# The norm of the third layer and its first router tokens, made tile by tile inside the last two attention sequences of the second layer

**Trace summary.** The page is one execution under the profiler, slowest core; times in us unless marked ns, Lnnn a source line. Parts: engine busy times, 40 slices in busy tenths (PEclk is TensorE's granted clock), DMA queues, the critical chain, the costliest instruction groups (busy, mean ns, idle before and its releaser), DMA issues.

```text
span 822.5 us, 12782 instructions
## 1 busy us (share of the span) xinstructions
PE 726.9 (88%) x4449; PEld 447.0 (54%) x4449; DVE 429.3 (52%) x1115; ACT 314.4 (38%) x643; POOL 216.7 (26%) x253
## 2 busy tenths in 40 slices
PE   5999899797899999999999997978999989719993
PEld 2544577343344444454677663646777736518882
DVE  1677354345322020443578832736666667727883
ACT  4342333523553332312566665442232355302220
POOL 0177000573600000002000001451222234744552
PEclk9999999999999999999999999988999999859996
DMA  9970200128937140103256106776675210112324
GB/s 348 423 178 26 65 13 27 55 48 104 305 88 133 33 77 20 32 20 68 39 87 106 16 3 284 235 197 105 117 140 114 45 52 17 53 51 62 83 66 159
DMA packets 83693, 84.16 MB, mean 102 GB/s; under 512 B 8321, under 2 KB 77978, under 8 KB 82736
## 3 DMA queue, kind: packets, MB, share of 16 engines
q1 hardware_dynamic: 77936, 73.40, 34.1%
q0 software_dynamic: 5696, 9.96, 5.7%
HBM read 52.99 MB, written 31.91 MB: 103 GB/s over the span
## 4 chain that ended last, share of the span: by engine, by line
PE 66%; DMA 9%; ACT 7%; DVE 6%; issue 5%; SPq 4%; POOL 3%; DVEq 0%; POOLq 0%; ACTq 0%
PE ps L1726 13%; DMA work<-xg 5%; PE ps L1019 3%; PE ps L1368 3%; POOL xg L881 3%; SPq L2356 3%; PE ps L1034 3%; PE ps L1035 3%; PE ps L1835 2%; PE ps L1131 2%; PE ps L1145 2%; PE ps L1133 2%; PE ps L1762 2%; PE ps L1810 2%; PE ps L1791 2%
## 5 line engine op out<-in xcount | busy, mean ns | idle before, releaser
L1726 PE MATMUL ps<-work,wb 128*128 128x512 f32 x256 | 112.3, 593 | 0.0
L1726 PEld LDWEIGHTS ps<-work,wb 128*128 128x128 f32 x256 | 47.7, 190 | 55.9 <-issue 55.8
L867 POOL DMA_INDIRECT xg<-work,slots x48 | 51.7, 1077 | 58.8 <-DVE work L676 35.5
L1951 ACT ACTIVATE work<-ps,cols 128x512 f32<-128x512 f32 x32 | 22.0, 686 | 94.3 <-PE ps L1726 94.3
L2602 ACT ACTIVATE work<-ps,work 128x128 f32<-128x128 f32 x96 | 27.4, 368 | 77.0 <-PE ps L2459 77.0
L892 POOL DMA_INDIRECT work<-yg,slots x32 | 32.8, 1024 | 80.5 <-DMA yg<-work 71.0
L1353 POOL DMA_INDIRECT yg<-work x39 | 38.1, 977 | 37.8 <-DVE work L1430 21.5
L2692 DVE TENSOR_TENSOR work<-ps,wb 128x512 f32<-128x512 f32 x64 | 41.9, 682 | 11.7 <-PE ps L2482 11.5
L1368 PE MATMUL ps<-work 128*128 128x128 f32 x312 | 44.8, 288 | 2.4 <-DVE work L1414 2.0
L1986 ACT ACTIVATE work<-ps 128x1024 f32<-128x1024 f32 x32 | 32.7, 1022 | 34.5 <-PE ps L1810 34.4
L2983 POOL MEMSET work<- 11x4096 bf16 x1 | 3.5, 3504 | 159.3 <-ACT work L1515 159.3
(11 more groups left out here) (386 smaller groups left out, 1635.4 us busy)
## 6 DMA issues: line engine op xcount, KB each, us to landing
wa<-in_w SPq DMA_DIRECT2D x1, 7680.0 KB, 21.9
xg<-work SPq DMA_DIRECT2D x3, 2145.0 KB, 15.9
wa<-in_w SPq DMA_DIRECT2D x1, 6144.0 KB, 18.6
work<-parts_k SPq DMA_DIRECT2D x30, 192.0 KB
work<-parts_r SPq DMA_DIRECT2D x24, 192.0 KB
wa<-parts_q SPq DMA_DIRECT2D x18, 192.0 KB
wa<-parts_k SPq DMA_DIRECT2D x18, 192.0 KB
parts_k<-work SPq DMA_DIRECT2D x24, 128.0 KB, 2.4
```

The costliest lines, as they stand in the source:

```text
L867: eng.indirect_dma_start(xg[L], bass.IndirectOffsetOnAxis(ap=slots[:, k, t:t + 1], axis=0), rows, None, bounds_check=SLOTS[L] - 1, oob_is_ ...
L1726: mm = eng.matmul(bank(H_BANK[o]), tern[nm][:, k * 512 + o * P:k * 512 + (o + 1) * P], src[k], start=(k == 0), stop=(k == 3))
```

**Starting point.**

| what | value |
|---|---|
| time, median of 3 runs | 831.89 us (830.59 to 832.25) |
| time of the profiled execution | 824.48 us |
| its span | 822.5 us |
| PE busy | 726.9 us (88%) |
| DVE busy | 429.3 us (52%) |
| ACT busy | 314.4 us (38%) |
| POOL busy | 216.7 us (26%) |
| granted TensorE clock, mean | 0.955 of full speed |

**Reference program.**

```python
x = x + _L0_attn_ref(xn, ...) + _L0_ffn_ref(xn, ...)
xn = _layernorm(x, axis=-1)
x = x + _L1_attn_ref(xn, ...) + _L1_ffn_ref(xn, ...)
xn = _layernorm(x, axis=-1)
x = x + _L2_attn_ref(xn, ...) + _L2_ffn_ref(xn, ...)
...
def _layernorm(x, axis=-1, eps=1e-05):
    m = jnp.mean(x, axis=axis, keepdims=True)
    v = jnp.var(x, axis=axis, keepdims=True)
    return (x - m) / jnp.sqrt(v + eps)
...
# L1 attention: 16 heads of 8, causal, softmax; then the output projection
y = y.transpose(0, 2, 1, 3).reshape(Bx, Tx, C)
return jnp.einsum('btc,cd->btd', y, W_proj) + b_proj
...
# L2: r, k, v, g from xn and the token before it; the FFN sends each token to one of 8 experts
xr = x @ wg_red.T
logits = xr @ wg_unit.T
gates = jax.nn.softmax(logits, axis=1)
indices_s = jnp.argmax(gates, axis=1)
```

**Modification.** The norm stage of the third layer as a stage of its own, and the two meetings around it, are taken out. Its steps for tiles 0 and 1 stand in rounds 6 and 7 of the attention, those of tile 2 in round 8, and those of tile 3 behind the last output projection, each behind the residual sum of its tile. The router's token blocks of groups 0 to 3 (three blocks each) are made in round 8 and behind it, those of groups 4 and 5 after the first r projection. The norm uses other banks of PSUM and other places of `work`, and its waits are on single steps instead of a meeting. The load of `w23` waits for the last weighted values instead of the meeting, and the table of exponentials that ACT loads before the attention is the one that has the logarithm too.

```diff
@@ -165,11 +165,12 @@
 
         for L in range(4):
-            steps(f"ln{L}_pe", ["cen0", "cen1", "var0", "cen2", "var1", "cen3", "var2", "var3"], 1,
-                  f"ln{L-1}_pe" if L else None)
+            steps(f"ln{L}_pe", ["cen0", "cen1", "var0", "cen2", "var1", "cen3", "var2", "var3"] if L != 2 else
+                  [f"{w}{i}" for i in range(NT) for w in ("cen", "var")], 1, f"ln{L-1}_pe" if L else None)
             steps(f"ln{L}_dve", [f"normed{i}" for i in range(NT)], 1, f"ln{L-1}_dve" if L else None)
             steps(f"ln{L}_act", ["sq0", "sq1", "log0", "rstd0", "sq2", "log1", "rstd1", "sq3", "log2", "rstd2",
-                                 "log3", "rstd3"], 1, f"ln{L-1}_act" if L else None)
+                                 "log3", "rstd3"] if L != 2 else
+                  [f"{w}{i}" for i in range(NT) for w in ("sq", "log", "rstd")], 1, f"ln{L-1}_act" if L else None)
 
 
@@ -526,7 +527,7 @@
             return range(a, min(a + 3, HALF * (g // 3 + 1)))
 
-        TOKEN_BANK = {0: [0, 1, 2, 3, 4, 5], 2: [0, 1, 2, 3, 4, 5], 3: [4, 5, 2, 0, 6, 1]}
+        TOKEN_BANK = {0: [0, 1, 2, 3, 4, 5], 2: [1, 2, 3, 4, 0, 5], 3: [4, 5, 2, 0, 6, 1]}
         COUNT3_BANK = 7
 
@@ -537,13 +538,15 @@
 
         def r_pe_tokens(L, eng, gs):
-            st, dv = s[f"r{L}_pe"], s["ln3_dve"]
+            st, dv = s[f"r{L}_pe"], s[f"ln{L}_dve"]
 
             at = COL_AT[f"ident{L}"][0]
             rw = cols[:, at:at + TW]
             for g in gs:
-                if L == 3:
+                if L:
                     eng.wait_ge(dv.sem, dv.at(f"normed{group(L, g)[-1] // 4}"))
+                if L == 2 and g < 2:
+                    eng.wait_ge(dv.sem, dv.at("normed1"))
                 for n, t in enumerate(group(L, g)):
                     mm = eng.matmul(ps[:, TOKEN_BANK[L][g], n * TW:(n + 1) * TW], xn[:, t * P:(t + 1) * P], rw,
@@ -560,9 +563,9 @@
                .then_inc(st.sem, 1)
 
-        def r_act(L, eng):
+        def r_act(L, eng, gs=range(6)):
             st, dv, pe = s[f"r{L}_act"], s[f"r{L}_dve"], s[f"r{L}_pe"]
-            for g in range(6):
+            for g in gs:
                 k, a = len(group(L, g)), group(L, g)[0]
 
...
@@ -620,6 +623,14 @@
         COUNT_BANK = 5
 
+        def r_logits(L, eng, g):
+
+            st, pe = s[f"r{L}_dve"], s[f"r{L}_pe"]
+            k = len(group(L, g))
+            eng.wait_ge(pe.sem, pe.at(f"t{g}"))
+            v = ps[:, TOKEN_BANK[L][g], 0:k * TW].rearrange("p (t c) -> p t c", c=TW)
+            eng.tensor_copy(R["lg"][:, 3 * g:3 * g + k, :], v[:, :, P:TW]).then_inc(st.sem, 1)
+
         def r_dve(L, eng):
             st, pe, ac = s[f"r{L}_dve"], s[f"r{L}_pe"], s[f"r{L}_act"]
@@ -634,11 +645,8 @@
 
             for g in range(6):
-                k = len(group(L, g))
-                eng.wait_ge(pe.sem, pe.at(f"t{g}"))
-                v = ps[:, g, 0:k * TW].rearrange("p (t c) -> p t c", c=TW)
-                eng.tensor_copy(R["lg"][:, 3 * g:3 * g + k, :], v[:, :, P:TW])\
-                   .then_inc(st.sem, 1)
+                if L == 0 or g >= 4:
+                    r_logits(L, eng, g)
                 n[0] += 1
             eng.wait_ge(st.sem, st.at("x5"))
@@ -1693,6 +1701,8 @@
         steps("g1_act", g1_act_names)
         steps("g1_dve", g1_dve_names)
+        CEN2_BANK, VAR2_BANK = [0, 1, 3, 5], [2, 2, 4, 0]
+        ln2_rs, ln2_sq = work[:, 8192:10240], work[:, 10240:12288]
         H_BANK = [7, 4, 5, 6]
         D_BANK = [3, 3, 3, 7]
@@ -1878,11 +1888,34 @@
 
                 eng.wait_ge(ac.sem, ac.at(f"y{2 * i + 1}"))
-                if i < 3:
+                if i < 2:
                     eng.wait_ge(dv.sem, dv.at(f"m{B - 1}_3_{i}"))
+                elif i == 2:
+                    eng.wait_ge(la.sem, la.at("log1"))
                 else:
-                    eng.wait_ge(dv.sem, dv.at("x0"))
+                    eng.wait_ge(ld.sem, ld.at("normed0"))
                 eng.matmul(bank(i % 3), mat("p1"), tile(y1, i), start=True, stop=True).then_inc(st.sem, 1)
+
+            ln, la, ld = s["ln2_pe"], s["ln2_act"], s["ln2_dve"]
+
+            def centred2(i):
+
+                eng.wait_ge(dv.sem, dv.at(f"x{i}"))
+                if i == 2:
+                    eng.wait_ge(ac.sem, ac.at(f"e{B - 1}_3"))
+                elif i == 3:
+                    eng.wait_ge(ac.sem, ac.at(f"f{B - 1}_3"))
+                eng.matmul(bank(CEN2_BANK[i]), tab("less"), tile(x, i), start=True, stop=True).then_inc(ln.sem, 1)
+
+            def var2(i):
+
+                eng.wait_ge(la.sem, la.at(f"sq{i}"))
+                if i == 0:
+                    eng.wait_ge(dv.sem, dv.at(f"m{B - 1}_3_2"))
+                elif i == 1:
+                    eng.wait_ge(la.sem, la.at("log0"))
+                eng.matmul(bank(VAR2_BANK[i]), tab("ones_d"), tile(ln2_sq, i), start=True, stop=True)\
+                   .then_inc(ln.sem, 1)
 
             eng.wait_ge(ld_w1, 16)
@@ -1922,7 +1955,24 @@
                     if (b, u) in OUT_AT:
                         out_project(OUT_AT[b, u])
-            meet("pe", eng)
+                    if (b, u) == (B - 2, 2):
+                        centred2(0)
+                    if (b, u) == (B - 1, 0):
+                        var2(0)
+                        centred2(1)
+                    if (b, u) == (B - 1, 1):
+                        var2(1)
+                    if (b, u) == (B, 0):
+                        centred2(2)
+                    if (b, u) == (B, 1):
+                        var2(2)
+                        r_pe_tokens(2, eng, [0])
+                    if (b, u) == (B, 2):
+                        r_pe_tokens(2, eng, [1])
+            r_pe_tokens(2, eng, [2])
+            centred2(3)
+            r_pe_tokens(2, eng, [3])
+            var2(3)
 
         def l1_act(eng):
@@ -1976,7 +2026,23 @@
                             max_row(0)
                     p1_part(eng, i, 2)
-            eng.preload_act_table(ACT.Exp)
+            ln, lp = s["ln2_act"], s["ln2_pe"]
+
+            def square2(i):
+
+                eng.wait_ge(lp.sem, lp.at(f"cen{i}"))
+                eng.activation(tile(ln2_sq, i), bank(CEN2_BANK[i]), ACT.Square).then_inc(ln.sem, 1)
+
+            def rstd2(i):
+
+                eng.wait_ge(lp.sem, lp.at(f"var{i}"))
+                eng.activation(tile(ln2_rs, i), bank(VAR2_BANK[i]), ACT.Ln, bias=eps_ap(EPS_LN), scale=DOWN)\
+                   .then_inc(ln.sem, 1)
+                eng.wait_ge(ln.sem, ln.at(f"log{i}"))
+                eng.activation(tile(ln2_rs, i), tile(ln2_rs, i), ACT.Exp, bias=epst[:, 4:5], scale=-0.5)\
+                   .then_inc(ln.sem, 1)
+
+            eng.preload_act_table_set("natural_log_exp_and_others")
             for b in range(B + 1):
                 for u in range(4):
@@ -2000,7 +2066,22 @@
                         eng.activation(y1[:, (b - 1) * SEQ:b * SEQ], ps[:, 7, 0:SEQ], ACT.Identity, bias=col("bv"))\
                            .then_inc(st.sem, 1)
-            meet("act", eng)
+                    if (b, u) == (B - 2, 3):
+                        square2(0)
+                    if (b, u) == (B - 1, 0):
+                        rstd2(0)
+                    if (b, u) == (B - 1, 1):
+                        square2(1)
+                    if (b, u) == (B - 1, 2):
+                        rstd2(1)
+                    if (b, u) == (B, 0):
+                        square2(2)
+                    if (b, u) == (B, 1):
+                        rstd2(2)
+            r_act(2, eng, range(0, 3))
+            square2(3)
+            r_act(2, eng, range(3, 4))
+            rstd2(3)
 
         def l1_dve(eng):
@@ -2054,6 +2135,13 @@
                 eng.wait_ge(st.sem, st.at(f"n1_{b}"))
                 eng.tensor_tensor(parts[:, 64:96], nrest, parts[:, 32:64], ALU.subtract).then_inc(st.sem, 1)
+
+            ln, la = s["ln2_dve"], s["ln2_act"]
+
+            def normed2(i):
+
+                eng.wait_ge(la.sem, la.at(f"rstd{i}"))
+                eng.tensor_tensor(tile(xn, i), bank(CEN2_BANK[i]), tile(ln2_rs, i), ALU.mult).then_inc(ln.sem, 1)
 
             for i in range(NT + 1):
@@ -2089,11 +2177,22 @@
                                           ALU.mult).then_inc(st.sem, 1)
                     t2_dve(eng, b, u)
+                    if (b, u) == (B - 1, 1):
+                        normed2(0)
+                    if (b, u) == (B - 1, 3):
+                        normed2(1)
+                    if (b, u) == (B, 1):
+                        normed2(2)
+                    if (b, u) == (B, 2):
+                        for g in range(2):
+                            r_logits(2, eng, g)
                     if (b, u) in OUT_AT:
                         attended(OUT_AT[b, u])
                 if b + 2 < B:
                     split(b + 2)
-            meet("dve", eng)
+            for g in range(2, 4):
+                r_logits(2, eng, g)
+            normed2(3)
 
         def c1_pool(eng):
@@ -2221,9 +2320,10 @@
```

(28 more changed lines are left out.)

**Outcome.** The edit saved 1.2% of the run time.

The changed kernel takes 822.07 us (median of 4, 816.35 to 823.40) against 832.07 us for the kernel before (median of 4, 830.59 to 833.31): a ratio of 0.9884, 95% interval [0.9854, 0.9914], or 7 to 12 us less. The forecast was 828.1 us in a range from 825.0 to 831.5, so the gain is more than twice as large as forecast.

What follows compares the result with a forecast made beforehand. The tensor engine first, then latency, was taken to bound the time where the change acts. The terms 5.3 + 4.3 - 4.6 - 1.2 gave a gain of 3.8 us, so 828.1 us, range 825.0 to 831.5.

Steps and rivals of the forecast that it cites:

- The chain: From the attention of the last sequences to the counts matmul: moving norm and tokens saves 3.8 us in sum.
- The last residual sum: Four matmul pairs moved into full PE cost 4.6 us, the third tile's rstd and tokens before the last projection 1.2 more.
- Its tile's norm: Behind the last residual sum only the last tile's chain stays: 5.0 us where 10.35 stood, a gain of 5.3.
- Tokens and choice of expert: Behind the last tile, four of sixteen tokens (1.0 us) and expert choice (2.1): 3.1 us for 7.4, gain 4.3.
- the price of the stretch before: Last residual sum to counts in the kernel before: norm priced at 10.35 us, all tokens at 3.94 us.
- The strongest way to the other side: Attention loop: squares and roots delay exponentials, PE waits 2.2 us per tile, earlier stores queue; near 834.5 us; slower 0.07.
- That the gain would be carried on: Behind the counts: scatter, stores and packing were expected to move up with the counts and PE.

**Why the prediction was wrong.**

The main cause of the measured gain is that PE no longer stands half empty between the last weighted values of the second layer and the router of the third, so that TensorE's granted clock no longer falls to half there. That is worth 4.8 us [2.7, 6.9], measured by the kernel before with 21 matmuls that nobody reads (idle matmuls) put into the gaps there and nothing else changed (ratio 0.9942). The shorter chain, which the prediction was about, is worth 3.2 us in the traces, so by these estimates it is the smaller part, though the interval of the other reaches below it. Together 8.0 us, within the interval of the measured gain: 8.9 us by the ratio 0.9893 [0.9857, 0.9929], and 7 to 12 us in the first comparison, of four executions each.

The executions as a whole agree. A straight line through 47 of the kernel before gives 7.1 us less for each 0.01 of mean granted clock, and the changed kernel's median clock is 0.006 higher. Compared at equal clock, with such a line for each set of rounds, the changed kernel keeps 2.1 us of its gain (give or take 1.7) and the kernel with the idle matmuls 1.1 (give or take 1.7). These are estimates: the first is of the size of the chain, the second can't be told from nothing. In which stretch those executions lost the clock can't be seen. In the traces it fell in this stretch in one of two of the kernel before, in neither of two of the changed kernel, and not in the one with the idle matmuls.

**The chain, forecast at 3.8 us: right, with small misses.** At full clock the stretch from the first output projection to the counts went from 39.67 to 36.50 us, and to 36.51 in a second trace.
- The last residual sum was to come 5.8 us later (4.6 for the matmuls in the full attention loop, 1.2 for the third tile's norm ahead of the last projection). It came 5.9 us later: it ends 27.8 us behind the first output projection (505.39 - 477.55) where it was 21.9 (500.04 - 478.12).
- Its tile's norm was to take 5.0 us in place of 10.35. It took 5.2 (505.39 to 510.58).
- Tokens and choice of expert behind it were to take 3.1 us in place of 7.4. They took 3.5 (510.58 to 514.05), with four token blocks at 1.2 us in place of 1.0.

**The step that failed: the price of the stretch before.** The prediction took 10.35 us for the norm, 3.94 us for the tokens and the rest of the tail from one trace in which the granted clock stood at 1.00 throughout this stretch, as if that were the kernel's usual execution; its sum (5.3 + 4.3 - 4.6 - 1.2) has no term for the clock. In a second trace of the same kernel the clock was at half for 13.6 us of that stretch, the tokens took 6.86 us, and the whole stretch 45.2 in place of 39.7. That this is the more usual case is inferred, as two traces can't count it: with the gaps filled the kernel gained 4.8 of those 5.6 us, and the median over its executions of the mean clock rose from 0.948 to 0.9565, which over 830 us is 2 x 0.0085 x 830 = 14 us less at half clock. For the change itself, 0.957 against 0.951 is 2 x 0.006 x 825 = 9.9 us less at half clock, and at the price in that trace (5.6 us for 13.6) an estimated 4.1 us. The mean clock of a single execution shows nothing of the kind: the trace that the prediction used had 0.955, the one with 13.6 us at half clock in this stretch 0.954, the one with the idle matmuls 0.951, for the clock falls in other stretches too.

The sign of it was in view: the profiled execution took 824.48 us where the plain ones took 830.59 to 832.25. Some 7 us of those executions were not in the trace, and in the stretch that the change touches PE was busy for 2.25 of 5.40 us and then 7.58 of 10.40. The price of the other case stood in the same trace: behind the first layer's norm, the same stage with the same gap ahead (2.35 us), the same 32 token matmuls took 6.84 us at half clock, where 3.94 was used.

**The strongest way to the other side** was that ScalarE would hold up the attention loop. It did not: the loop took the four matmul pairs at 4.4 us (16.7 to 21.2 us from the first output projection to the last weighted values), about what PE needs for them. The 834.5 us that the prediction named for this case can't be added up from its terms: 2.2 us for each of the two tiles in the loop on top of 828.1 is 832.5, and the stores were given no price.

**That the gain would be carried on** was right for the start of the third layer: the scores of its attention start 31.5 us behind the counts in both first traces. Behind that nothing of the change can be seen: from the counts to the end of the span the kernel before took 304.7 and 303.9 us in its two traces, the changed one 307.0 and 303.1.

The tokens were forecast as a term of the chain. With the norm moved and the tokens left behind it, the kernel gained 6.2 us [4.2, 8.3] over the kernel before, and its clock (median 0.952) fell back between the two. So moving the tokens adds some 2.7 us to the gain (8.9 - 6.2, from different rounds and within their noise). By that version's one trace they shorten the chain by an estimated 1.2 us and keep the clock up, worth an estimated 2.8; which share is the larger in the usual execution is not shown.

The Trainium skill ("TensorE: Matmul & The Clock Gate", section "What's actually happening") says that TensorE's clock has two levels, 1.2 and 2.4 GHz, that the low one is the default and that activity releases it. These traces agree: granted shares of 0.50 and 1.00. The Trainium skill says in that section too that the number of matmuls a kernel runs at the low level while it warms up differs from run to run, and that this warming up costs less than 1% of a typical span. No run here measures the warming up alone. What differs here lies in the middle of the kernel: 13.6 us at half clock in one trace of a stretch and none in the other, and filling that stretch was worth 4.8 of 830 us, 0.6%, as much as the chain that the change was forecast by.

**What to carry to other kernels.**

Compare the profiled execution's own time with those of the plain executions before you price anything by its trace: a trace that is faster than every plain time may leave out what the usual execution pays. Then look for the same instructions at another clock, elsewhere in the trace or in a second one; the mean clock of one execution doesn't say where it was lost, that of many executions tells two kernels apart. A latency chain with a half-empty TensorE is to be priced twice, by its steps and by the clock that it can lose, and matmuls moved into its gaps can return as much by the clock as by the chain. To tell the two apart, fill the gaps with matmuls that nobody reads and change nothing else.

**What the runs showed of the hardware.**

In the second trace of the kernel before, the clock fell to half at 495.1 us though PE had not stood idle for as much as 1 us at a time: since the last weighted values (end 491.17) its gaps were 0.91 us at most, with PE busy for 1.74 of 3.93 us. The second fall, at 508.7, came in a gap of 2.40 us. The same gaps did not bring the clock down in the first trace, so one kernel has it both ways. At half clock a pair of 128x512 f32 matmuls took 2.07 us in place of 1.13, and 32 token matmuls 6.86 us in place of 3.94. With 21 bf16 matmuls of 128x128 by 512 columns, identity against a mask, in these gaps (9 in a row took 2.11 us), the granted clock stood at 1.00 through the stretch in the one trace taken, and over the executions the median of the mean clock was 0.9565 in place of 0.948.
